# Hybrid block on one core: the bias of ln1's normalisation is made ahead of the scan instead of behind it

## The edit

In each round VectorE's instruction for the bias of ln1 moves from behind the two scan instructions to a place ahead of the product with the root (`tgx <- zz, tgx`) and the scan. It waits for the same semaphore as before. Nothing else is changed.

```diff
                 if on(C5):
                     split(r - C5, qh, ql, qh_done, ql_done, v["bq"], q_stored, q_banks)
+                if on(A0):
+                    ln1.dve_shift(dve, r, r % 2)
                 if on(A1):
                     u = r - A1
                     dve.wait_ge(sq_done, u + 1)
...
                         dve.tensor_tensor_scan(hh[u % 2][:, f, :], aa[:, f, :], tgx[:, f, :], start, ALU.mult, ALU.add)\
                            .then_inc(h_done, 1)
-                if on(A0):
-                    ln1.dve_shift(dve, r, r % 2)
```

## The program it belongs to

```python
x = x + attn_a(layernorm(x))        # gated linear recurrence
x = x + ffn(layernorm(x))
x = x + attn_b(layernorm(x))        # attention with relative positions
x = x + ffn(layernorm(x))

def layernorm(x):
    return (x - mean(x)) / sqrt(var(x) + 1e-5)

def attn_a(x):
    x = x @ W_in + b_in
    gate_x, gate_a = sigmoid(x @ W_gx + b_gx), sigmoid(x @ W_ga + b_ga)
    log_a = -8.0 * gate_a * softplus(a_param)
    a, scale = exp(log_a), sqrt(1.0 - exp(2.0 * log_a))
    h = scan(h * a + scale * gate_x * x)          # over the tokens
    return h @ W_out + b_out
```

## Baseline

| | before |
|---|---|
| time, median of 3 runs | 6122.83 us (6118.51 to 6122.87) |
| profiled execution: its own time | 6114.85 us |
| profiled execution: span | 6112.0 us |
| mean granted TensorE clock | 0.961 |
| PE, DVE, ACT, POOL busy, share of the span | 92%, 74%, 74%, 70% |
| one round of `project` (bias to bias of ln1, 605.35 to 642.89) | 37.5 us |
| one scan instruction (L671), mean | 3170 ns |
| PE idle before ln1's transposes, 300 to 1130 us, 22 rounds | 83.8 us |
| ACT idle before ln1's normalisation, same stretch | 52.5 us |
| DVE's bias of ln2 (f_shift, L172), same stretch, mean | 2043 ns |

### One profiled run, no edit

The page is one execution under the profiler, slowest core; times in us unless marked ns, Lnnn a source line. Parts: engine busy times, 40 slices in busy tenths (PEclk is TensorE's granted clock), DMA queues, the critical chain, the costliest instruction groups (busy, mean ns, idle before and its releaser), DMA issues. The chain is left out here.

```text
span 6112.0 us, 148685 instructions
## 1 busy us (share of the span) xinstructions
PE 5630.2 (92%) x58240; PEld 3146.2 (51%) x58240; DVE 4551.4 (74%) x7565; ACT 4499.7 (74%) x8306; POOL 4249.5 (70%) x4596
## 2 busy tenths in 40 slices
PE   4889999869999999999999999999999999998777
PEld 2555555525555555555555555555555555554445
DVE  5999999956767667667666677676667667775999
ACT  5888878737777777777777777777777777776555
POOL 3655555538888888888888888888888888885111
PEclk8999999979999999999999999999999999999888
DMA  1222222257777777777777777777777777774332
GB/s 44 74 87 90 91 87 85 78 162 220 221 221 219 221 223 219 222 219 224 221 220 223 219 222 222 218 221 219 222 216 222 221 218 222 216 224 149 104 111 90
DMA packets 835630, 1101.26 MB, mean 180 GB/s; under 512 B 69936, under 2 KB 780660, under 8 KB 834932
## 3 DMA queue, kind: packets, MB, share of 16 engines
q1 hardware_dynamic: 834932, 1091.77, 59.1%
HBM read 568.20 MB, written 523.23 MB: 179 GB/s over the span
## 5 line engine op out<-in xcount | busy, mean ns | idle before, releaser
L1116 DVE TENSOR_REDUCE at_mx_sb<-at_mx 128x1 f32<-128x512 f32 x4096 | 2633.4, 684 | 1152.9 <-PE at_mx L1192 1152.7
L1038 ACT ACTIVATE at_p<-at_st 128x512 f32<-128x512 f32 x4096 | 2226.2, 596 | 425.3 <-PE at_st L1162 394.9
L1013 POOL TENSOR_TENSOR at_pos<-at_win,at_one 128x384 f16<-128x384 f32 x2048 | 1694.8, 828 | 624.4 <-DMA at_win<-scr_tab 622.9
L1015 POOL TENSOR_TENSOR at_pos<-at_win,at_pos 128x384 f16<-128x384 f32 x2048 | 1878.9, 917 | 160.5
L1032 ACT ACTIVATE at_tab<-at_tab_bank 128x384 f32<-128x384 f32 x2048 | 1008.7, 493 | 622.1 <-PE at_tab_bank L1204 592.9
L1226 PE MATMUL at_o<-at_p,at_v 128*32 128x256 f32 x16384 | 1308.9, 391 | 0.2
L1179 PE MATMUL at_mx<-at_k,at_q 55*128 55x128 f16 (+3 forms) x6912 | 1029.1, 292 | 2.0 <-DVE at_mx_sb L1116 0.8
L1151 PE MATMUL at_st<-at_q,at_k 55*128 55x512 f16 (+3 forms) x6912 | 1017.6, 295 | 0.8 <-ACT at_p L1038 0.2
L1162 PE MATMUL at_st<-at_ident_h,at_pos 128*128 128x128 f16 x11264 | 966.7, 219 | 0.0
L1162 PEld LDWEIGHTS at_st<-at_ident_h,at_pos 128*128 128x128 f16 x11264 | 736.9, 98 | 75.0 <-issue 57.2
L1204 PE MATMUL at_tab_bank<-at_wt,at_q 51*128 51x384 f16 x2048 | 675.9, 330 | 93.9 <-DMA at_q<-scr_far 31.1
(11 more groups left out here) (187 smaller groups left out, 6540.9 us busy)
## 6 DMA issues: line engine op xcount, KB each, us to landing
scr_tab<-at_tab SPq DMA_DIRECT2D x1024, 384.0 KB, 3.5
at_win<-scr_tab SPq DMA_DIRECT2D x1024, 384.0 KB, 4.2
at_k<-scr_k SPq DMA_DIRECT2D x768, 64.0 KB, 3.0
scr_v<-pj_vp SPq DMA_DIRECT2D x32, 1024.0 KB, 5.3
at_v<-scr_v SPq DMA_DIRECT2D x128, 256.0 KB, 3.1
pj_xl<-in_x SPq DMA_DIRECT2D x32, 512.0 KB, 6.3
scr_x<-pj_xb SPq DMA_DIRECT2D x32, 512.0 KB, 2.9
at_q<-scr_q SPq DMA_DIRECT2D x256, 64.0 KB
```

The lines of the kernel that those rows point to most:

```text
L1013: pool.tensor_tensor(part[:, 0:TW], src[:], one[:].to_broadcast([P, TW]), ALU.mult).then_inc(tab_hi, 1)
L1015: pool.tensor_tensor(part[:, LO:WW], src[:], part[:, 0:TW], ALU.subtract).then_inc(tab_lo, 1)
L1038: act.activation(pt[s % PTS][:, hh * CH:(hh + 1) * CH], st[unit(n, s, hh) % RING][:], ACT.Exp)\
L1116: dve.tensor_reduce(mx[i // NT][:, kh, hh * NT + i % NT:hh * NT + i % NT + 1], mx_bank[unit(p, w, hh) % RING][:], AX_X, ALU.max, negate=True)\
```

## Measured

Faster: a run takes 1.3% less time than it did.

| | before | after |
|---|---|---|
| median | 6120.67 us (6114.32 to 6122.87, 4 runs) | 6037.06 us (6034.71 to 6043.06, 4 runs) |
| profiled execution: span | 6112.0 us | 6035.7 us |
| mean granted TensorE clock | 0.961 | 0.972 |
| one round of `project` (f_diff to f_diff, mean over 300 to 1100 us) | 37.54 us | 34.74 us |

The ratio is 0.9865, with a 95% interval of 0.9854 to 0.9877. 83.6 us were saved, and the round is 2.80 us shorter: 83.6 / 2.80 = 30 rounds' worth of a stage of 37 rounds, of which 27 have work for all its parts. In the two traces VectorE's last instruction on a tile of `project` starts at 1291.5 us before and at 1212.0 after, and what follows lasts 4820.5 and 4823.7 us. So the whole gain lies in the first stage.

A forecast was written before the change was run, and what follows sets the result against it. VectorE bounds the first stage, idling about 2.9 of a 37.5 us round; a 2.3 us delay against 2.8 us of waits at most leaves the round at 37.5 us, 0 to -6 us over 32 rounds: 6121 us, between 6095 and 6162.

The forecast's parts named there:

- The moved instruction would meet the addition of b_out: VectorE's four-element bias instruction, behind GpSimd's addition: about 2.2 us plus 0.1 of waiting, in place of 0.13.
- the product, the scan and all behind them would come 2.3 us later on VectorE: VectorE's work behind the moved bias instruction in each round: all of it delayed by 2.3 us.
- 2.8 us of waits that can go: VectorE's waits: lnt copies 0.49 and 0.16, about 1.1 at f_xk, up to 1.02 before xin; 2.8 at most, absorbing 2.3.
- TensorE would gain little: The transposes' second half writes a bank freed by VectorE's vp additions, which stand behind the scan and come 2.3 us later.
- The way to be faster: VectorE issues the bias before GpSimd's addition starts: round loses 1 us or more, time near 6085 us; chance of faster 0.2.
- The way to be slower: VectorE's later work meets other GpSimd operations, half of 2.3 us passes through: 35 us, 6158 us; chance of slower 0.3.

## Review

### Why the prediction was wrong

The prediction said no change, 6121 us with 6095 to 6162 around it; the kernel took 6037.06 us.

The main cause of the outcome: the early bias lets ScalarE begin ln1's normalisation 3.5 us ahead of VectorE's vp additions in place of 0.1 us behind them, and with it TensorE's transposes, ScalarE's copies and GpSimd's lower half of h come sooner (h is the scan's result; its lower half is what is left beside its float16 copy). VectorE, which sets the pace of the round, loses less time for it in three places: 1.00 us less on the way from vp to f_diff, 1.14 in f_diff and f_xk (the token mixing of the ffn), 0.91 before the sum of the recurrence's output with the input. It pays 0.31 us more for the bias, the product and the scan together, 0.20 of it because the bias waits for the inverse root. 0.31 - 1.00 - 1.14 - 0.91 = -2.74 us, the difference of the two rounds read (37.54 and 34.80). That it is the early bias and not the rearranged work on VectorE was shown from both sides. With a copy of the instruction that nobody reads issued early and the real one left behind the scan, the kernel took 6124.95 us against 6122.86 before. With the bias early and GpSimd's addition held back until it was made, so that the scan pair took 6.26 us again, it took 6030.62 us.

TensorE's clock rose along with it (0.91 granted over 300 to 1100 us before, 0.98 after), but is a small part of the gain. In the round read the value product still took 4.45 us, and 2.74 us were gained; the 15 rounds in which it took 2.78 us are some 0.2 us shorter still, and the mean over all is 2.80. With the bias early and the lower half of h held back, 0.95 was granted and the time, 6111.1 us, was nearly that of before (6119.41).

- **The moved instruction would meet the addition of b_out and cost about 2.2 us: right.** It took 2.31 us; GpSimd's addition began at 634.35 and lasted 2.35.
- **Therefore the product, the scan and all behind them would come 2.3 us later on VectorE: wrong, and this is the step that failed.** The stretch that holds them grew by 0.31 us. The scan pair was taken as 6.26 us of work. It was some 2.3 us of work and 3.9 of waiting for two GpSimd operations: where GpSimd made the bias and both long operations came behind the scans, the pair took 2.34 us. The first scan was held by the addition of b_out, the second by the lower half of ka. Moving the bias in front let the addition run out under the bias; the first scan then met the lower half of ka, and the second met nothing. In all orders tried in which both operations fell among these instructions, VectorE was held once by each: the stretch took 8.78 us before, 9.09 after, 9.01 with the addition held back and 8.80 with the bias between the two scans. Only where GpSimd made the bias, and both fell beside the vp additions instead, was the held time gone (4.80 us). The trace of before had the sign of it: a GpSimd addition that ended at 638.89, in the middle of the scan pair, right behind which the lower half of ka took 3.04 us although the same kind of operation takes 2.14 elsewhere.
- **VectorE has 2.8 us of waits that can go (0.65 for the copies of lnt, 1.1 at f_xk, 1.02 before xin, the recurrence's input product): right in place and nearly in size.** They came out as 1.00, 1.14 and 0.91, together 3.05. They were meant to absorb a delay; there was hardly one, so they became the gain. The prediction's own numbers with 0.31 in place of 2.3 give (0.31 - 2.8) x 32 = -80 us, against -83.6 measured. With its 2.3 the same sum gives -16 us; the prediction put it at 0 to -6.
- **TensorE would gain little, since the second half of the transposes waits for VectorE's vp additions: half right.** That wait is there in the new trace (1.50 us). But vp itself came only 0.31 us later in its round, not 2.3, so the transposes were complete sooner and the value product of the ffn began 1.27 us behind vp's start in place of 4.00.
- **The way to be faster was seen in the wrong place.** It was given as VectorE winning the race against the addition, with 6085 us. Holding the addition back so that VectorE does win brings 6030.62 us, a ratio of 0.985 (0.9834 to 0.9867) to the kernel before where the change had 0.9865 (0.9854 to 0.9877): the intervals overlap, and the race hardly matters.
- **The way to be slower, later VectorE work meeting other GpSimd operations, is real but did not happen here.** In the changed kernel xin's lower half starts ahead of GpSimd's lower half of xk, by 0.99 us in the round shown (652.40 against 653.39) and by only 0.23 or 0.24 in the 15 commonest rounds. With h's lower half on GpSimd held until f_diff was made, VectorE came behind it, was held 1.7 us, and the kernel took 6111.1 us, 0.1% from the time before.

The Trainium skill, "SBUF — State Buffer", section "Who interferes with whom", says that a VectorE instruction with two SBUF inputs contends with a GpSimd instruction that reads SBUF, and that whichever comes second is blocked until the first ends. The traces agree, the scan included: it reads two SBUF tiles, and took 3.03 us behind GpSimd's operation and 1.2 us by itself. Applied to the trace of before, that rule tells to split the 6.26 us of the scan pair into work and waiting.

The 1.00 us between vp and f_diff can be followed in the starts of the two timelines. VectorE's part of the attention's scores for far positions, which waits for a ScalarE copy that stood behind the late normalisation, starts 2.79 us behind vp before and 2.63 after. The first lower half of lnt comes 1.23 and 0.65 us behind that, the second 0.85 and 0.60 behind the first. That is 0.16 + 0.58 + 0.25 = 0.99: all of it is waiting for ScalarE, and the prediction had the last two (0.65) but not the first. What stays open is why TensorE's value product is slow in 9 of the 24 rounds of the changed kernel (4.06 to 5.29 us) and fast in the others.

### What to carry to other kernels

Before an instruction's duration goes into a sum, look at what the neighbouring engine does in the same microseconds: the same scan took 1.2 us alone and 3.0 to 3.3 us beside GpSimd, and moving a 2.3 us meeting from one instruction to another cost 0.3 us. Where both GpSimd operations came beside VectorE instructions that read PSUM, VectorE was not held and the kernel took 5966.73 us, nearly twice the gain of the change. On the engine that sets the pace, put ahead of long work the small result that others wait for, even where it looks dear. Then check the order of the next meetings, since in most rounds a lead of 0.23 us at xin's lower half stood between the changed kernel and a hold of 1.7 us.

### What the runs showed of the hardware that was not expected

- The scan over 128x512 float32 took 3.17 us on average in the kernel before, 1.21 to 1.27 where no GpSimd operation had begun ahead of it (with GpSimd making the bias: means of 1212 and 1272 ns over 24 each).
- An instruction of four elements per partition took 0.13, 0.99, 2.04 or 2.31 us, according to how much of GpSimd's operation was left. In the other direction GpSimd's operations of four elements took 1.04 and 1.14 us beside VectorE's product and scan, against 0.20 for the addition to the variance in the same round.
- VectorE instructions that read a PSUM bank were not held: with the bias made by GpSimd, the vp additions took 1.39 us and the lower half of k 1.40 while GpSimd ran, and before they took 1.40 and 1.39 with GpSimd idle.
- TensorE's granted clock changed along with the idle time in front of ln1's transposes, though no matmul was changed. Before, TensorE sat idle 3.80 us there and the value product behind took 4.67 to 4.79 us in every round. In the changed kernel the idle time is split by four transposes into 1.25 and 1.50 us, and the product took 2.78 us in 15 of 24 rounds and 4.06 to 5.29 in the others. With the bias made by GpSimd and one gap of 1.2 to 1.3 us in the two rounds read, it took 2.78 or 2.79 in all. That the gap is the cause was not tried apart.

The stretch of 300 to 1100 us of the kernel before, of the changed kernel and of the one with GpSimd's bias (stretch, length, busy time and count of PE, PEld, DVE, ACT and POOL, granted clock, DMA share, GB/s):

```profile
300.00:1100.00 800.00, 716.20 (x4246) 455.84 (x4244) 732.59 (x1231) 640.36 (x1013) 442.54 (x276) 0.91 0.28 87
```

```profile
300.00:1100.00 800.00, 735.42 (x4604) 459.64 (x4605) 763.01 (x1336) 689.03 (x1095) 451.63 (x300) 0.98 0.29 93
```

```profile
300.00:1100.00 800.00, 760.00 (x4929) 483.49 (x4928) 742.26 (x1397) 723.63 (x1155) 565.09 (x367) 1.00 0.31 99
```

1.00 is 2.4 GHz throughout; 0.91 is a mixture of 2.4 and 1.2 GHz.
